# A transformer layer: the row maxima of six batches laid as rows by VectorE and a DMA, other work of the attention stage reordered, and four projections moved behind a branch

## The edit

- The maxima of batches 1 to 6 are laid as a row by four 32x32 transposes on VectorE into `row_max_t`, and one DMA each from there into row R of `lat_hm`. Batches 0 and 7 keep the TensorE transposes and the ScalarE copy.
- On VectorE, the layer norm statistics of batch b+3 go between the twelve maxima, from behind `add_x1`; `lo_lat(n, 1)` goes ahead of `post_stats`; `weigh_lo` reads the weights of the same step.
- On GpSimd, `rstd_post` goes ahead of `copy_hm` and `lo_weights` ahead of the last four `causal`; the constant rows of `lat_l1` are written later, each after a wait.
- The four projections of the last batch, two of which lay ahead of the branch, all come behind it, with the statistics, scaling and addition that use them. The first two output chunks of the first `hidden2` are computed together, in the order in which `h1` comes.

```diff
     OT = 2
     NG = NT // OT
+
+    Q = 32
+    QUADS = P // Q
+
     W1, W2, WH1, WH2, W3 = 0, 1, 2, 2 + KC, 2 + 2 * KC
     WK = W3 + 1
     w_at = [range(0, 2), range(2, 3), range(3, 5), range(5, 6), range(6, 8), range(8, 9), range(9, WK), range(0)]
...
         s_down_col = sb("s_down_col", [P, 1])
         ident = sb("ident", [P, P])
...
         mask_own = sb("mask_own", [P, BANK], BF16)
+        row_max_t = sb("row_max_t", [Q, P])
         max_junk = sb("max_junk", [P, 2, BANK], BF16)
         ones = sb("ones", [P, 2])
         lo_max = sb("lo_max", [P, 1])
...
             lat_hl = [sb(f"lat_hl{p}", [P, T], F32R, one) for p in range(2)]
             lat_l1 = [sb(f"lat_l1{p}", [R + 1, T], F32R, one) for p in range(2)]
             lat_hm = [sb(f"lat_hm{p}", [R + 1, T], F32R, one) for p in range(2)]
...
-            row_max = sb("row_max", [P, 2, NT], F32, one)
+            row_max = sb("row_max", [P, 2, Q], F32, one)
...
+            def move_max_row(b):
+
+                sp.wait_ge(max_joined, b + 1)
+                row = lat_hm[b % 2][R:R + 1, :].bitcast(F32).rearrange("o (t p) -> o t p", p=P)
+                sp.dma_start(row, row_max_t[0:NT, :]).then_inc(max_row_moved, 16)
+
+            for b in range(1, B - 1):
+                move_max_row(b)
             sp.dma_start(scales[:], s_mlp).then_inc(s_loaded, 16)
...
             pool.wait_ge(ln1_rstd, 2)
-            st.then(pool.memset(lat_l1[0][R:R + 1, :].bitcast(F32), -0.5))
-            pool.memset(lat_l1[1][R:R + 1, :].bitcast(F32), -0.5).then_inc(consts_ready, 1)
+            pool.wait_ge(xn_dve_ready, HALVES)
+            pool.memset(lat_l1[0][R:R + 1, :].bitcast(F32), -0.5).then_inc(consts_ready, 1)
...
+            rstd1(1)
             copy_hm(0, 0)
-            rstd1(1)
             copy_hm(0, 1)
+            pool.wait_ge(hm_ready, HALVES)
+            pool.memset(lat_l1[1][R:R + 1, :].bitcast(F32), -0.5).then_inc(consts_ready, 1)
+            pool.wait_ge(consts_ready, 2)
             for j in range(GT):
                 causal(0, j)
             for b in range(B):
...
                     rstd1(b + 2)
                 elif b + 2 == B:
                     rstd_both(0)
+                if b > 0:
+                    rstd_post(b - 1)
+                else:
+                    rstd1(2)
+
                 if b + 1 < B:
                     copy_hm(b + 1, 0)
                     copy_hm(b + 1, 1)
-                if b > 0:
-                    rstd_post(b - 1)
-                if b == 0:
-                    rstd1(2)
-                causal(b, 4)
-                causal(b, 5)
-                causal(b, 6)
-                causal(b, 7)
                 for k in w_at[b]:
                     lo_weights(k)
+                for j in range(GT, NT):
+                    causal(b, j)
...
             def copy_max_row(b, h, bank):
-                act.wait_ge(max_row_done, HALVES * b + h + 1)
+                act.wait_ge(max_row_done, HALVES * (b // (B - 1)) + h + 1)
                 act.copy(lat_hm[b % 2][R:R + 1, h * BANK:(h + 1) * BANK],
                          bank[0:1, h, :]).then_inc(max_row_ready, 1)
...
                     normalise(b + 2, range(6, 8))
                 exp(b, 8)
                 exp(b, 9)
-                if n == B:
-                    copy_o(b, 0, ps_prep[:, 1, :])
                 exp(b, 10)
                 exp(b, 11)
                 if b + 2 < B:
                     copy_xt(b + 2, 0)
-                if n == B:
-                    copy_o(b, 1, ps_prep[:, 1, :])
                 if n < B:
                     copy_yt(b, 1)
                 if b + 2 < B:
                     copy_xt(b + 2, 1)
                 if n < B:
-                    copy_max_row(n, 0, ps_max)
-                    copy_max_row(n, 1, ps_max)
+                    if n == B - 1:
+                        copy_max_row(n, 0, ps_max)
+                        copy_max_row(n, 1, ps_max)
...
-            def mlp_step(g, has_t=True, has_3=True, has_y=True, last_o=False):
+            def mlp_step(g, has_t=True, has_3=True, has_y=True, first=False, second=False):
                 silu(g, 0)
                 silu(g, 1)
-                if last_o:
+                if first:
                     copy_yt(B - 1, 1)
+                if second:
+                    copy_o(B - 1, 2, ps_prep[:, 1, :])
                 if has_3:
                     hi_h2(g - 1, KC - 1)
                 if has_y:
...
                 silu(g, 2)
                 hi_h1(g, 1)
                 silu(g, 3)
+                if first:
+                    copy_o(B - 1, 0, ps_prep[:, 1, :])
+                if second:
+                    copy_o(B - 1, 3, ps_prep[:, 1, :])
                 if has_3:
                     gelu3(g - 1, 0)
                 hi_h1(g, 2)
-                if last_o:
-                    copy_o(B - 1, 2, ps_prep[:, 1, :])
                 hi_h1(g, 3)
-                if last_o:
-                    copy_o(B - 1, 3, ps_prep[:, 1, :])
                 if has_3:
                     gelu3(g - 1, 1)
                     hi_h3(g - 1, 0)
...
                         hi_h3(g - 1, c)
                 for c in range(KC):
                     gelu2(g, c)
+                    if first and c == 0:
+                        copy_o(B - 1, 1, ps_prep[:, 1, :])
                     if c < KC - 1:
                         hi_h2(g, c)
             act.wait_ge(s_loaded, 32)
-            mlp_step(0, has_3=False, has_y=False, last_o=True)
-            mlp_step(1, has_y=False)
+            mlp_step(0, has_3=False, has_y=False, first=True)
+            mlp_step(1, has_y=False, second=True)
...
                 v.wait_ge(max_ready, NMX * (b + 1))
                 two = slice(GT, NT)
                 ins = v.tensor_tensor(row_max[:, 0, two], row_max[:, 0, two], row_max[:, 1, two], ALU.max)
+                if 0 < b < B - 1:
+                    st.then(ins)
+                    if b > 1:
+                        v.wait_ge(max_row_moved, 16 * (b - 1))
+                    for k in range(QUADS):
+                        s = slice(k * Q, (k + 1) * Q)
+                        ins = v.transpose(row_max_t[:, s], row_max[s, 0, :])
                 ins.then_inc(max_joined, 1)
...
                 n = b + 1
                 lo_lat(n, 0)
+                lo_lat(n, 1)
                 if b > 0:
                     last = post_stats(b - 1, range(2, NG))
-                lo_lat(n, 1)
                 take_max(n, 0, 1)
                 if b == 0:
                     ln1_variance(2, ln1_stats(2, 1))
...
                 take_max(n, 2, 3, 4)
                 if b == 0:
                     ln1_scale(2)
-                take_max(n, 5, 6, 7, 8, 9, 10, 11)
+                take_max(n, 5)
+                next_stats(b, 0)
+                take_max(n, 6, 7, 8)
+                ins = next_stats(b, 1)
+                take_max(n, 9, 10)
+                next_variance(b, ins)
+                take_max(n, 11)
                 join_max(n)
                 post_stats(b, range(0, 2))
+                weigh_lo(b)
                 if b > 0:
-                    weigh_lo(b - 1)
                     add_x1(b - 1)
+
+            def next_stats(b, half):
+
                 if b + 3 < B:
-                    ln1_stats(b + 3, 0)
-                    ln1_variance(b + 3, ln1_stats(b + 3, 1))
+                    return ln1_stats(b + 3, half)
+                if b + 3 == B:
+                    v.wait_ge(x1_ready, 1)
+                    return x1_stats(half, at=GT * half)
+
+            def next_variance(b, ins):
+                if b + 3 < B:
+                    ln1_variance(b + 3, ins)
                 elif b + 3 == B:
-
-                    v.wait_ge(x1_ready, 1)
-                    x1_stats(0)
-                    both_variance(0, x1_stats(1, at=GT))
+                    both_variance(0, ins)
...
                 if has_x:
                     ins = x1_stats(g + 2)
+                if last_stats:
+                    post_variance(B - 1, post_stats(B - 1, range(NG)))
...
-                    if last_stats and c == 0:
-                        post_variance(B - 1, post_stats(B - 1, range(2, NG)))
-                    if last_norm and c == 0:
+                    if last_stats and c == 1:
                         add_x1(B - 1)
...
-            fold_values()
             ln1_stats(1, 0)
             ln1_variance(1, ln1_stats(1, 1))
+            fold_values()
...
-            st.then(weigh_lo(B - 2))
...
-            post_stats(B - 1, range(0, 2))
             v.wait_ge(s_loaded, 32)
             v.wait_ge(x1_ready, B - 1)
-            mlp_step(0, has_3=False, has_y=False, last_stats=True)
-            mlp_step(1, has_y=False, last_norm=True)
+            mlp_step(0, has_3=False, has_y=False)
+            mlp_step(1, has_y=False, last_stats=True)
...
                     h = n // FIRST
-                    pe.wait_ge(max_row_ready, HALVES * b + h + 1)
+                    if 0 < b < B - 1:
```

(66 more changed lines are left out.)

## What the kernel has to compute

```python
latent = ln(x) @ W_basis.T                       # R = 64
scores = (latent @ latent.T) / sqrt(R)           # per batch, causal, 1024 x 1024
y = softmax(scores) @ (ln(x) @ W_v.T + b_v)      # 16 heads share one softmax
x = x + ln(y @ W_o.T + b_o)
h = silu(ln(x) @ w1.T * s1) * (ln(x) @ w2.T * s2)   # 512 wide
h = gelu(h @ h1.T * s3); h = gelu(h @ h2.T * s4)
x = x + ln(h @ w3.T * s5)
```

## Baseline

| what | value |
| --- | --- |
| median of 3 runs | 541.9 us (540.73 to 543.05) |
| the profiled execution: time, span | 541.26 us, 539.5 us |
| TensorE busy, granted clock over the span | 506.1 us (94%), 0.995 |
| VectorE, ScalarE, GpSimd busy | 412.7, 416.5, 133.3 us |
| 60 to 90 us: TensorE, VectorE, ScalarE, GpSimd busy | 28.66, 25.78, 22.23, 12.75 us |
| 180 to 210 us: TensorE, VectorE, ScalarE busy | 25.39, 18.63, 20.99 us |
| 300 to 500 us: TensorE busy | 200.00 us |
| `lay_max`, start in two batches running | 85.36 and 106.86 us |

### Profiler output for the unedited kernel

How to read it: one execution, slowest core, us unless ns; L and a number is a source line. 1 busy time by engine, 2 the same in 40 slices (tenths; PEclk the granted TensorE clock), 3 DMA queues, 4 the chain that set the end, 5 groups by cost and what they waited for, 6 DMA issues and landing times.

```text
span 539.5 us, 7730 instructions
## 1 busy us (share of the span) xinstructions
PE 506.1 (94%) x2324; PEld 390.9 (72%) x2324; DVE 412.7 (76%) x1166; ACT 416.5 (77%) x728; POOL 133.3 (25%) x160
## 2 busy tenths in 40 slices
PE   5878999989999989999999999999999999999993
PEld 4546766657566567888888888888888888888781
DVE  6868789788797576797797787877967977976754
ACT  3668677687675489798898898898897987988862
POOL 5326245343454202020210211211211202102021
PEclk9999999999999999999999999999999999999997
DMA  6740000000000000000000000000000000000001
GB/s 174 250 119 1 2 0 1 1 2 0 1 1 1 2 1 1 0 1 19 20 0 19 19 0 19 19 0 19 19 0 19 0 19 19 0 19 19 0 21 40
DMA packets 19097, 11.76 MB, mean 22 GB/s; under 512 B 897, under 2 KB 17666, under 8 KB 19074
## 3 DMA queue, kind: packets, MB, share of 16 engines
q1 hardware_dynamic: 19074, 11.48, 7.1%
HBM read 7.28 MB, written 4.19 MB: 21 GB/s over the span
## 4 chain that ended last, share of the span: by engine, by line
PE 75%; DVE 17%; ACT 3%; issue 2%; POOL 1%; DMA 1%; POOLq 0%; DVEq 0%; ACTq 0%
PE ps_h L1196 42%; PE ps_yt L1028 6%; PE ps_g L1196 5%; PE ps_y L1196 5%; PE ps_u L1196 5%; PE ps_max L988 2%; DVE max_junk L694 2%; DVE x_sb L733 2%; DVE lat_hl L683 2%; DVE lat_l L686 2%; PE ps_s L1010 2%; DVE bn L640 2%; DVE post_bn L711 2%; PE ps_prep L1041 2%; PE ps_s L1012 1%
## 5 line engine op out<-in xcount | busy, mean ns | idle before, releaser
L1196 PE MATMUL ps_h<-h_hi,w_hi 128*128 128x512 f32 x512 | 201.3, 393 | 1.7 <-ACT h_full L556 1.1
L1196 PE MATMUL ps_h<-h_lo,w_hi 128*128 128x512 f32 x512 | 199.4, 389 | 0.0
L1196 PEld LDWEIGHTS ps_h<-h_hi,w_hi 128*128 128x128 f32 x512 | 96.2, 188 | 22.7 <-DVE h_lo L813 1.7
L1196 PEld LDWEIGHTS ps_h<-h_lo,w_hi 128*128 128x128 f32 x512 | 96.2, 188 | 19.3
L359 POOL TENSOR_TENSOR ln_rstd<-ln_var,minus_half 128x8 f32<-128x8 f32 (+1 forms) x19 | 27.9, 1466 | 238.5 <-DVE ln_var L251 238.5
L807 DVE SCALAR_TENSOR_TENSOR h_full<-ps_u,scales,gate 128x512 f32<-128x512 f32 x64 | 47.7, 748 | 44.1 <-ACT gate L545 44.1
L1028 PE MATMUL ps_yt<-probs,xa 128*128 128x512 f32 (+1 forms) x192 | 74.4, 491 | 0.7 <-POOL probs L348 0.7
L556 ACT ACTIVATE h_full<-ps_h,scales 128x512 f32<-128x512 f32 x64 | 44.1, 690 | 25.7 <-PE ps_h L1196 14.0
L440 ACT ACTIVATE probs<-ps_s 128x512 f32<-128x512 f32 (+1 forms) x96 | 45.0, 492 | 24.2 <-PE ps_s L1012 23.5
L818 DVE TENSOR_TENSOR h_lo<-h_full,h_hi 128x512 fp32r<-128x512 f32 x64 | 44.4, 709 | 16.5 <-ACT h_hi L561 16.4
L988 PE MATMUL ps_max<-lat_hh 128*128 128x512 f32 (+2 forms) x96 | 46.5, 499 | 10.9 <-DVE row_max L694 8.3
(11 more groups left out here) (115 smaller groups left out, 939.6 us busy)
## 6 DMA issues: line engine op xcount, KB each, us to landing
out_dram<-x_sb SPq DMA_DIRECT2D x16, 256.0 KB, 2.3
x_sb<-x_dram SPq DMA_DIRECT2D x7, 512.0 KB, 3.5
w_raw<-w_mlp_t_dram SPq DMA_DIRECT2D x1, 2816.0 KB, 12.2
x_sb<-x_dram SPq DMA_DIRECT2D x2, 256.0 KB, 3.2
w_basis<-w_basis_dup_t_dram SPq DMA_DIRECT2D x1, 64.0 KB, 3.6
w_v_sb<-w_v_dram SPq DMA_DIRECT2D x1, 64.0 KB
w_o_sb<-w_o_t_dram SPq DMA_DIRECT2D x1, 64.0 KB
w_vx<-b_v_dram SPq DMA_DIRECT2D x1, 0.5 KB
```

Source lines behind the costliest of these rows:

```text
L1196: ins = pe.matmul(bank, w[:, chunk, cols], h[:, k, :], start=(k == 0 and n == 0), stop=(k == len(weights) - 1 and n == len(passes) - 1))
```

## Expected

VectorE was taken to pace one stretch of every attention batch, though TensorE is busiest. Waits and row, 7.5 us together, branch, 1 to 1.5, and first batch, about half, made about 9.5 us less: 532.5 us, range 525.5 to 540.

## Timing with the edit

Faster: a run takes 2.8% less time than it did.

The kernel after the change takes 526.76 us (median of 4 runs, 525.57 to 527.61) against 541.81 us before (one more run was added to the three of the table above, which gave 541.9). The ratio is 0.972, with a 95% interval of 0.969 to 0.9749: it is 15 us, 2.8%, faster. The profiled execution took 526.3 us; its span is 524.6 us, 14.9 us under that of before.

What follows compares the result with a forecast made beforehand.

Steps and rivals of the forecast that it cites:

- The waits for maxima end, 5 us: Attention stage: nearly all of TensorE's waits for VectorE's maxima, 5.5 us in 8 waits, should end, saving 5 us.
- The statistics move into slack: VectorE in attention: 1.64 us of statistics leave the tight stretch for its 11.9 us of waiting for TensorE's score chunks.
- GpSimd moves away from the addition, 2.18 us, which shrinks: Attention batches: VectorE's addition, 2.18 us, should shrink once GpSimd's weight subtraction no longer runs beside it.
- The row, 4 us: Join to first scores: VectorE transposes, about 0.5 us, and a DMA start scores 0.5 to 0.9 us earlier in six batches.
- The two terms overlap, so 7.5 us: Attention stage: the 5 us of ended waits and 4 us of the row overlap in part, counted together as 7.5 us.
- The branch, 1 to 1.5 us: Around the branch: two projections leave the first MLP matmuls' way, first hidden chunks wait less; gain 1 to 1.5 us.
- The first batch, half a microsecond: First batch: a gain of about half a microsecond on VectorE.
- The strongest way to the slower side: Six batches: the row's DMA lands in 3.2 us, scores start over 1 us late, about 546 us; slower overall: 0.09.

## Looking back

### Why the prediction was right, and where its steps were off

The main cause of the measured 15 us is that VectorE no longer sets the length of an attention batch. Between the join of one batch's maxima and the first and third maximum of the next, VectorE worked without a pause, and TensorE waited for it ahead of its third and fifth chunk of maxima. After the change these waits are gone from the six batches, but for 0.07 us in two of them, and a batch in the middle of the stage takes 19.1 us on average instead of 21.5. Changes of order did most of it, and each leans on the others: with the statistics alone put back, the kernel took 546.58 us, 18.5 us more than with the change, as the ratios to the kernel before give it; with GpSimd's order alone put back (and VectorE's scan of `w_lo` one batch later, as that order needs), 533.67 us; and the statistics moved alone, on the kernel before, changed nothing (ratio 0.9984, 0.9967 to 1.0001). The laying of the row by VectorE and a DMA is worth 4.2 us on top (532.19 us without it), but costs 5.6 us when it is made alone (ratio 1.0103). That orders and row work together is shown by these runs. How they share the 13.7 us that the six batches gained is read from the trace with the row laid by TensorE and ScalarE again: the six batches took 127.16 us before, 116.52 with the orders alone and 113.42 with both, so 10.6 us are the orders' and 3.1 us the row's. The new place of `lo_lat(n, 1)` and the new start weren't run by themselves, so their own shares aren't shown.

The prediction was 532.5 us with a range of 525.5 to 540; the direction and the mechanism held, and the gain was 15 us and not 9.5. Step by step:

- **The waits for maxima end, 5 us.** The end of these waits was right; the size was not, and this is the term that was mis-sized most: the changes of order gave 10.6 us in the six batches. The prediction took the 5.5 us that the list of waits put down to VectorE. Another 2.5 us in three waits before the same matmuls stood under ScalarE's copy of `yt`, though by the kernel's code the matmul waits for VectorE's maximum; in one of them both ended at 72.89 us. Together they are 8.0 us of idle time. The other 2.6 us were recorded as busy time: a matmul that waits doesn't overlap the one before it, and the same matmuls of the six batches are recorded with 118.73 us before and with 116.12 once only the orders had changed.
- **The statistics move into slack.** True, and no reason by itself. The prediction named 1.64 us; with six small operations behind them the statistics take 2.6 us. Of these, the kernel with this edit alone gave back 1.36 us to a wait for ScalarE's copy of `o_sb`, and 0.85 us to a second operation caught by GpSimd. The prediction had no term for the new order of `lo_lat`, and without it and GpSimd's new order the move is worth nothing. Which of the two is needed more wasn't run.
- **GpSimd moves away from the addition, 2.18 us, which shrinks.** Wrong in its object. The 2.18 us are the addition by itself, before and after; before, it was longer in every second batch (3.09 us beside GpSimd's subtraction of two weight chunks). But with GpSimd's old order put back into the new kernel it took 2.18 or 2.19 us in five of six cases, and the kernel was still 6.8 us slower. What mattered was that `ln_bias` and `post_v`, 0.16 us each, take 1.0 us beside GpSimd's copies of `lat_hm`. The new order puts GpSimd's power in between and so keeps them apart.
- **The row, 4 us.** Right in its size with everything else in place: 4.2 us by the times, 3.1 us in the six batches of the traces. From the join to the scores it took 2.91 us, the 0.74 us less that the prediction expected. The transposes took 0.84 us, not 0.5. The prediction didn't price their place in VectorE's tight stretch: with the row alone moved, on the kernel before, TensorE waited 13.3 us for maxima in the six batches, and the kernel became slower. Even in the changed kernel the row is worth 0.74 us where VectorE scans one weight chunk and 0.43 us where it scans two (19.70 us a batch against 18.96 and 19.27).
- **The two terms overlap, so 7.5 us.** They did not: the 10.6 us of the orders and the 3.1 us of the row add up to the 13.7 us measured. Once VectorE's stretch is short enough, TensorE has no idle time left in these batches, and then the work taken from TensorE counts beside the waits.
- **The branch, 1 to 1.5 us.** With the old branch put back the kernel took 1.5 us more, as predicted; the intervals of the two ratios overlap (0.9721 to 0.9773 and 0.969 to 0.9749), so the size is rough.
- **The first batch, half a microsecond.** It was 1.0 us in the profiled executions, 0.16 us of it an earlier landing of the first loads of `x` (3.70 against 3.86 us).
- **Not foreseen:** step 0, from the scores of its first latents to the first scores of batch 1, became 1.5 us longer. VectorE's and GpSimd's timelines of the kernel after show it:

```profile
31.75 3.21 DVE L672 SCALAR_TENSOR_TENSOR ln_bias<-ln_mean,ln_rstd 128x8 f32<-128x8 f32 x1
```

```profile
31.68 2.03 POOL L355 TENSOR_TENSOR lat_hm<-lat_hh,ones 64x512 fp32r<-64x512 f32 x2
33.67 2.48 POOL L381 TENSOR_TENSOR w_lo<-w_raw,w_hi 128x512 fp32r<-128x512 f32 x2
```

In step 0 the power that `ln_bias` waits for stands directly ahead of the copies and subtractions, so that `ln_bias` starts just behind GpSimd and ends only when GpSimd is through three of its four operations. TensorE then waits 1.16 and 0.55 us for maxima. In the later batches the power for the second layer norm, which waits for VectorE itself, stands in between, and `ln_bias` takes 0.16 us. With GpSimd's old order put back, `ln_bias` took 0.15 us in step 0 too, and the step 19.18 us instead of 20.52.

That the time lay inside the range is in part luck. The six batches gave 6.2 us more than the 7.5 us counted for them, and step 0 took 1.5 us back; without that loss the time would have been about 525.3 us (526.8 less 1.5, an estimate), below the range.

The strongest way to the slower side, a row that lands late, didn't occur: behind the last transpose the scores began 1.9 us later (102.30 - 100.42), and 0.13 us of that was waiting.

### What to carry to other kernels

Look for the stretch in which the pacing engine has no idle time, and price every edit by whether it makes that stretch longer or shorter; the same row transfer was worth 4.2 us of gain or 5.6 us of loss, by the length of one stretch on another engine. Don't take the listed idle time for the whole cost of a wait: compare the starts of the matmuls around it with the same two where nothing waits. A move of work into slack has to be followed to the next thing that the engine then meets: a wait for a third engine and a collision with GpSimd took back 2.2 of 2.6 us. Test parts of a joint change in both directions: the move of the statistics was worth 18.5 us when it was put back, and nothing when it was made alone.

### What the runs showed of the hardware

- A VectorE operation on eight elements a lane with two inputs in SBUF, 0.16 us by itself, took up to 1.01 us when it met a GpSimd copy of 64x512, until that copy was over, and 3.21 us when GpSimd had two copies and two subtractions back to back, until the third of the four was over. The Trainium skill, "SBUF — State Buffer", section "Who interferes with whom", says that a VectorE instruction with two SBUF inputs contends with a GpSimd instruction that reads SBUF, and its section "SBUF: two separate sides" that the one that starts first has the shared pair for the whole instruction, while the other blocks. The trace agrees on the blocking; in the case of 3.21 us it lasted over three instructions. The scan of one chunk of weights, a reduction with one input, took 0.67 us after the change with GpSimd at rest (at 101.25 us) and 0.67 us before beside GpSimd's subtraction (at 84.76 us): it wasn't touched.
- Of ten waits of TensorE for 2.0 to 2.6 us, in two kernels, five were followed by a fall of the granted clock, and the length of the wait alone didn't decide it. With the statistics put back behind the addition in the new kernel, a wait of 2.02 us left the granted clock at 1.00 and one of 2.62 us was followed by 0.57 to 0.58 for four microseconds, which cost 1.6 us beside the 0.6 us of the longer wait. With the row moved alone, on the kernel before, a wait of 2.02 us was followed by a granted clock of 0.50 and one of 2.64 us by 1.00.
- A wait of TensorE that was listed with 0.85 us moved the start of the next matmul by 1.01 us, as the matmul no longer began inside the one before it.
- Four transposes of 32x32 on VectorE took 0.84 us, and the row of 4 KB was in another tile's partition within 1.9 us of the last one, with the issue by SyncE in it.
